# Five buffers for the patches of a channel instead of three, and the rest of x loaded by SyncE

**Profile.** How to read it: one execution, slowest core, us unless ns; L and a number is a source line. 1 busy time by engine, 2 the same in 40 slices (tenths; PEclk the granted TensorE clock), 3 DMA queues, 4 the chain that set the end, 5 groups by cost and what they waited for, 6 DMA issues and landing times. The chain is left out here.

```text
span 1538.0 us, 25929 instructions; the slowest of 8 cores (1525.5 to 1538.0 us)
## 1 busy us (share of the span) xinstructions
PE 1153.3 (75%) x7744; PEld 1040.3 (68%) x7744; DVE 628.9 (41%) x826; ACT 565.6 (37%) x778; POOL 355.1 (23%) x1094
## 2 busy tenths in 40 slices
PE   3877999698777776777776977777777777758877
PEld 3767999598766776777776977676777767712222
DVE  3676776333434444443332344434333433312222
ACT  2554666332333333333332333333333333333333
POOL 1100000002333333333330033333333333300000
PEclk8997999899888888888888998888888888888898
DMA  9965999955555555555555645555565556589998
GB/s 240 272 173 176 335 336 331 290 166 144 146 146 145 147 144 147 148 148 154 144 152 157 177 117 147 147 146 147 143 147 148 146 148 154 137 244 307 290 298 241
DMA packets 130198, 289.42 MB, mean 188 GB/s; under 512 B 26709, under 2 KB 51882, under 8 KB 130048
## 3 DMA queue, kind: packets, MB, share of 16 engines
q1 hardware_dynamic: 122896, 262.79, 62.7%
q0 software_dynamic: 3360, 11.80, 3.0%
q10 hardware_dynamic: 3808, 13.17, 2.3%
HBM read 194.70 MB, written 93.00 MB: 187 GB/s over the span
## 5 line engine op out<-in xcount | busy, mean ns | idle before, releaser
L520 PE MATMUL psC<-y_high,mat_high 128*128 128x256 f32 x1152 | 383.4, 333 | 251.4 <-DVE mat_low L605 237.8
L601 DVE TENSOR_TENSOR y_low<-d,y_high 128x1024 fp32r<-128x1024 f32 x192 | 236.7, 1233 | 535.4 <-ACT y_high L563 459.3
L520 PEld LDWEIGHTS psC<-y_high,mat_high 128*128 128x128 f32 x1152 | 259.3, 225 | 259.6 <-issue 259.5
L563 ACT CAST y_high<-d 128x1024 fp32r<-128x1024 f32 x192 | 201.0, 1047 | 583.4 <-DMA d<-y_d 558.3
L520 PE MATMUL psC<-y_high,mat_low 128*128 128x256 f32 x1152 | 363.6, 316 | 0.0
L520 PE MATMUL psC<-y_low,mat_high 128*128 128x256 f32 x1152 | 363.3, 315 | 0.0
L520 PEld LDWEIGHTS psC<-y_high,mat_low 128*128 128x128 f32 x1152 | 260.4, 226 | 0.0
L520 PEld LDWEIGHTS psC<-y_low,mat_high 128*128 128x128 f32 x1152 | 258.7, 225 | 0.0
L714 PE MATMUL psD<-g,w_out 96*96 96x512 f32 x268 | 142.5, 688 | 45.6 <-ACT g L695 39.2
L648 POOL COPY shared<-d 128x64 f32<-128x64 f32 x192 | 55.1, 287 | 496.9 <-DMA d<-y_d 455.4
L508 PE MATMUL psC<-feat,shared 112*128 112x192 f32 x768 | 130.1, 333 | 26.0 <-DMA shared<-in_basis 25.9
(11 more groups left out here) (89 smaller groups left out, 1421.0 us busy)
## 6 DMA issues: line engine op xcount, KB each, us to landing
d<-y_d SPq DMA_DIRECT2D x384, 271.8 KB, 4.3
y_d<-y SPq DMA_DIRECT2D x64, 544.0 KB, 5.7
g<-g_d SPq DMA_DIRECT2D x33, 768.0 KB, 20.0
shared<-in_basis SPq DMA_DIRECT2D x96, 224.0 KB, 2.8
g_d<-shared SPq DMA_DIRECT2D x192, 104.0 KB
y_d<-y SPq DMA_DIRECT2D x64, 272.0 KB, 5.0
xp<-in_x_patches SPq DMA_DIRECT2D x17, 768.0 KB, 12.2
xr<-in_x_tiles SPq DMA_DIRECT2D x33, 384.0 KB, 17.0
```

The lines of the kernel that those rows point to most:

```text
L520: pe.matmul(out[:, j * NT:(j + NJ - 1) * NT], mat[mk][:, t // 2 % 2, start:start + 128], parts[yk][:, q % 2 * (NJ - 1) * NT:(q % 2 + 1) * ...
L563: act.copy(split(y_high, t % H_RING), own_patches(t)).then_inc(high_set, 1)
L601: v.tensor_tensor(split(y_low, t % L_RING), own_patches(t), split(y_high, t % H_RING).bitcast(F32), ALU.subtract).then_inc(low_set, 1)
```

**Timings so far.**

| | before |
|---|---|
| median of 3 runs | 1534.47 us (1533.28 to 1535.53) |
| profiled execution's own time | 1539.52 us |
| its span, slowest core (core 4) | 1538.0 us |
| spans of the 8 cores | 1525.5 to 1538.0 us |
| mean granted clock by core | 0.864 to 0.882 |
| busy: PE, VectorE, ScalarE, GpSimd | 75%, 41%, 37%, 23% |
| d<-y_d, 384 DMAs of 271.8 KB | 4.3 us from issue to landing (median) |
| mean of an L520 matmul | 315 to 333 ns |

**Reference program.**

```python
def _L0_conv_ref(x, w_in, w_dw, w_dw3, w_dw5, fft_filt, w_out):      # x: (4, 96, 256, 256), HID = 192, C2 = 384
    x = jnp.einsum('oc,bchw->bohw', w_in, x)
    xp = x.reshape(b, C2, h // P, P, w // P, P).transpose(0, 1, 2, 4, 3, 5)     # patches of 8 x 8
    xf = jnp.fft.rfft2(xp.astype(jnp.float32))
    xf = xf * fft_filt
    xp = jnp.fft.irfft2(xf, s=(P, P))
    x = xp.transpose(0, 1, 2, 4, 3, 5).reshape(b, C2, h, w)
    x12 = _dwconv(x, w_dw)                                           # 3 x 3, each channel by itself
    x1, x2 = (x12[:, :HID], x12[:, HID:])
    x1_3 = jax.nn.relu(_dwconv(x1, w_dw3))
    x2_5 = jax.nn.relu(_dwconv(x2, w_dw5))
    x = jax.nn.gelu(x1_3, approximate=False) * x2_5
    return jnp.einsum('oc,bchw->bohw', w_out, x)
...
x = x + _L0_conv_ref(_gn(x), ...)                                    # _gn: group norm, 32 groups
```

**Modification.** The ring of d grows from 3 to 5 buffers and that of y_low from 2 to 3. A load is issued five channels ahead, at the same place of SyncE's program; at the start of a chunk of 96 the store and the loads of the matrix basis now stand ahead of it. The space comes from the scratch of the dynamic DMAs, which is set to 1024. In the first stage the 30 loads of `x_rest` go from GpSimd's queue to SyncE's, between the loads of the patches.

```diff
@@ stage_spectra, sync
+            def load_rest(n):
+
+                wait(sp, x_used, n - X_RING + 1)
+                sp.dma_start(xs[:, n % X_RING], io["x_rest"][:, n * STEP:(n + 1) * STEP]).then_inc(x_in[n % X_RING], 16)
             sp.dma_start(dft[:], io["dft"]).then_inc(dft_in, 16)
             for g in range(P_RING - 1):
                 load_patches(g)
+                load_rest(g)
...
             for g in range(P_RING - 1, GROUPS):
                 load_patches(g)
+                for n in range(2 * g - P_RING + 1, min(2 * g - P_RING + 3, NSTEP)):
+                    load_rest(n)
...
-        @block.gpsimd
-        def _(pool):
-            for n in range(NSTEP):
-
-                wait(pool, x_used, n - X_RING + 1)
-                pool.dma_start(xs[:, n % X_RING], io["x_rest"][:, n * STEP:(n + 1) * STEP]).then_inc(x_in[n % X_RING], 16)
-
@@ stage_conv
-    D_RING, H_RING, L_RING = 3, 3, 2
+    D_RING, H_RING, L_RING = 5, 3, 3
...
-            for t in range(D_RING - 1):
+            for t in range(D_RING):
                 load(t)
             for n in range(B_RING, PIECES):
                 load_basis(n)
             for t in range(HID):
-                if t + D_RING - 1 < HID:
-                    load(t + D_RING - 1)
+                if t % CHUNK and t + D_RING < HID:
+                    load(t + D_RING)
                 if t:
                     store(t - 1)
-                if t and t % CHUNK == 0:
-                    for k in range(PIECES):
+                if t % CHUNK == 0:
+                    for k in range(PIECES if t else 0):
                         load_basis(t // CHUNK * PIECES + k)
+                    load(t + D_RING)
@@ kernel
-    nc = bass.Bass("TRN2", target_bir_lowering=False)
+    nc = bass.Bass("TRN2", target_bir_lowering=False, dynamic_dma_scratch_size=1024)
```

**Forecast.** With waits gone, TensorE near 3.0 us and DMA engines at 2.86 us a channel were taken as nearly one floor; 3.2 instead of 4.76 us over 192 channels saves 300 us, giving 1236 us, between 1190 and 1330.

**Effect.** The edit saved 21.5% of the run time.

The kernel now takes 1204.85 us (median of 4 runs, 1204.2 to 1205.63) against 1533.88 us before: ratio 0.7854, 95% interval 0.784 to 0.7868, or 329 us less. SyncE's loads and stores of the convolution stage (L457 to L465) have the same lines of `kernel.py` in all kernels; the lines of the other engines are one further on where SyncE's loop is the changed one (L521 is then the L520 of before).

What follows compares the result with a forecast made beforehand.

Steps and rivals of the forecast that it cites:

- ScalarE's wait for d: Convolution stage: 217.2 us waiting for d delays the matrices' low part; TensorE thereby waits 1.32 us a channel, which goes.
- about four channels: Convolution stage: with five buffers a load is issued about four channels ahead instead of two, landing before ScalarE asks.
- the time at the lower clock: Convolution stage: TensorE leaves waits at the lower clock; most of that time goes, as in the second stage's 1.00.
- 3.2 us a channel remain: Convolution stage: the forecast pace after the change, 3.2 us a channel against 4.76 before.
- near 3.0: Convolution stage: TensorE's own time, in us a channel, once its waits and most lower-clock time are gone.
- The one channel whose time was given for the full clock: Convolution stage: a traced channel of 3.17 us, first matmul to end of last, following one of 5.03 us.
- The other 0.2 us: Convolution stage: the step from near 3.0 to 3.2 us a channel, for stores of g queueing behind loads.
- The 2.86 us a channel: Convolution stage: the DMA engines' 2.8 us a channel at a share of 0.98, taken as nearly TensorE's floor.
- The expected gain from the channels: Convolution stage: 192 channels times 1.56 us, 300 us saved.
- the first stage and the making of matrices: Outside the channels: both counted as unchanged, within 8 us.
- The way to the other side: First and convolution stages: x_rest delays patches, queued loads delay stores of g, TensorE idles; near 1590 us, slower with 0.03.

**Why the prediction was right, and where a size was off.**

The main cause: the load of a channel's patches d was begun too late, because in SyncE's program it stood behind a store that waits for the gate of an earlier channel (VectorE's last step of it); begun further ahead, it takes TensorE's waits away. Two runs show it from both sides. With three buffers as before and the load one channel further ahead in the program, and nothing else, the kernel took 1260.91 us instead of 1536.86. With all five buffers and the load at its old place, two channels ahead, it took 1558.55 (its cores 0 to 3 1531 to 1539), and TensorE still waited 56 of 200 us. By how many channels ahead the load stands, the pace from 420 to 620 us was 4.77 us a channel at two (4.63 with five buffers), 3.26 at three (3.28 with five buffers), 2.77 at four and 2.77 at five. Away from the starts of the two chunks no load waited for a free buffer in any of these traces; the number of buffers only bounds how far ahead a load can stand. The Trainium skill says in "DMA: Bandwidth & Descriptors", section "Anatomy of one DMA — SWDGE (gpsimd) path", that a DMA's wait on a semaphore is made by the issuing sequencer before dispatch, not by the DMA engines; this trace agrees: SyncE's queue spent 105.4 of 200 us at the store's wait, with the next load behind it.

The steps of the pace fit a loop in the programs. In the kernel before, the load of channel t+2 comes after the gate of channel t-2 and its stores; ScalarE's copy of channel t+2 waits for that load, ScalarE's gelu of channel t stands behind the copy in its program, and the gate of channel t needs the gelu. So two channels pass in one turn, 9.5 us on average before (two times 4.77). As an estimate, the same turn shared by three channels is 3.2 us a channel (3.26 measured), and by four 2.4, which is less than the 2.77 that TensorE needs: from four on TensorE sets the pace.

The prediction, 1236 us with a range of 1190 to 1330, held the measured 1204.85. The total came closer than its terms, because two errors had opposite signs: on the slowest core the channels gave 59 us more than forecast, and the first stage and the first making of matrices, counted as unchanged, took back 29. Point by point:

- That ScalarE's wait for d, by way of the late matrices' low part, is what TensorE waits for: right. After the change neither wait occurs from 420 to 620 us, where TensorE is busy for all 200 us. The lead of a load, put at "about four channels", is five in the program; four and five measured the same.
- That with these waits the time at the lower clock goes: right. The granted clock of the stretch rose from 0.86 to 1.00, and the mean of a matmul of 256 columns from 400 to 600 us was 283 to 298 ns instead of 315 to 333 over the kernel before.
- That 3.2 us a channel remain: too high; this is the mis-sized term. It measured 2.80 us over a whole chunk (268.8 us for 96 channels) and 2.77 in its middle. The wait was sized rightly (1.32 us; 1.35 of the 4.77 us were idle from 420 to 620 us, and none after), but TensorE's own time, 3.4 us a channel with much of it at the lower clock, was taken to fall to "near 3.0" and fell to 2.77. The one channel whose time was given for the full clock took 3.17 us from its first matmul to the end of its last; in it the first three matmuls still came more slowly (1108.09 to 1108.76 us, 0.67 us, against 0.44 after the change), and the end of its last overlaps the next channel's start by some 0.16 us. The other 0.2 us were added for stores of g queueing behind loads; such a wait took only 3.9 us of ScalarE's time in 200 us, none of TensorE's. The 2.86 us a channel that the prediction took for a floor of the DMA engines was none: at a share of 0.96 they worked 2.66 of 2.77 us, so they are now nearly as full as TensorE.
- The expected gain from the channels, 192 times 1.56 us or 300 us: measured 359 us, from 4.67 to 2.80 us a channel over whole chunks.
- That the first stage and the making of matrices stay within 8 us: wrong. On the slowest core the first stage grew by 18.2 us and the first making by 10.4; by the median of the eight cores by 13 and 10. The first is shown by a run: with only the loads of x_rest moved to SyncE, the kernel took 1548.89 us instead of 1536.86, and its second stage began 12 us later (138.8 against 127.2, medians of the cores). The second goes with the loads of d that stand ahead of the matrix basis in SyncE's queue: by the median of the cores the making took 72 to 75 us in three kernels with two loads ahead, 77 and 78 in two with three, 82 to 83 in three with four or five. That is a trend over kernels that differ in other things too, not an isolated cause.
- The third buffer for the low parts, which the prediction left out of its sum, is worth nothing: with two again, 1202.49 us. Nor is the fifth buffer for d: with four, 1204.08 us.
- The way to the other side, in which x_rest holds up the patches and deep loads delay the stores until TensorE idles: its first half came true, in 13 us by the median core (a load of patches landed 18.0 us after its issue instead of 12.2, medians); its second didn't, since TensorE doesn't idle at all in the stretch.

The 5.6 us that the end of the span gained lie within the spread of the cores: from the last channel to the end they took 183 to 192 us before and 180 to 189 after.

**What to carry to other kernels.**

When an engine waits for a load, look first at what the issuing queue was doing when the load could have gone out: here it sat at another transfer's wait, and moving the load ahead in the program was the cure, with buffers only as the room for it. Follow the load around to the wait it stands behind: if that is a loop, the time of one turn over the pace of the busiest engine gives the lead that is needed (here 9.5 over 2.77, or 3.4, so four; an estimate). Then find it by its dose: two, three and four channels gave 4.77, 3.26 and 2.77 us, and the fifth nothing, because TensorE was then always busy. For the pace of a busy engine, measure from start to start, not from the first start to the last end.

**What the runs showed of the hardware that was not expected.**

**The same bytes took longer in one queue.** The first stage moves the same data by both kernels. The DMA view of the kernel before, 0 to 110 us, and of the one after, 0 to 125 us:

```profile
DMA packets 6855, 26.33 MB, mean 239 GB/s; under 512 B 1125, under 2 KB 1626, under 8 KB 6832
...
q1 hardware_dynamic: 3488, 14.44, 49.7%
q0 software_dynamic: 3360, 11.80, 42.5%
```
```profile
DMA packets 6855, 26.33 MB, mean 211 GB/s; under 512 B 1125, under 2 KB 1626, under 8 KB 6832
...
q1 hardware_dynamic: 6848, 26.24, 95.3%
```

Packets and bytes are equal, and in both kernels the DMA engines are full from 40 to 100 us (1.02 busy), yet they moved 268 GB/s before and 228 after (257 to 280 over the eight cores before, 228 to 246 after). The Trainium skill says in "DMA: Bandwidth & Descriptors", section "Issuing engine by pattern", that the hardware path of SyncE and ScalarE is generally faster than GpSimd's software path; this stage became longer when its loads went to that path. It is no test of one path against the other, since before both ran side by side: whether the second queue, the way in which its descriptors are made or the order of the loads gave the difference wasn't tried.

**GpSimd's copies stretch under VectorE's subtraction.** From 420 to 620 us the copy of 64 x 32 into `d_top` took a mean of 694 ns (L655), against 234 before (L654), and GpSimd was busy for 2.3 us a channel (166 us for 72 channels) instead of 1.8 (75 us for 42). The timeline of the kernel after:

```profile
498.86 1.23 DVE L602 TENSOR_TENSOR y_low<-d,y_high 128x1024 fp32r<-128x1024 f32 x1 [0.56 <-ACT y_high L564]
498.91 1.27 POOL L655 COPY d_top<-d 64x32 f32<-64x32 f32 x1
```

The copy ends 0.1 us after the subtraction within which it starts (500.18 against 500.09). So do all 32 of the 72 copies at this line that start within a subtraction, 0.08 to 0.11 us after its end; they took 1.17 us on average, and the 26 that overlap no work of VectorE took 0.23. The Trainium skill says in "GPSIMD Engine Reference", section "1. Specifications", that GpSimd's interfaces to SBUF are shared with VectorE, with contention where a VectorE instruction has two inputs in SBUF; L602 has two, and the trace agrees. GpSimd's 2.3 us a channel are a figure to watch beside the DMA engines' 2.66 and TensorE's 2.77.
